# Fewer one-hot column picks, DMA issues moved from SP to ACT, and x turned ahead of the ranks in a three-layer edge network

**Profile.** One profiled execution on the slowest core, in us unless ns is written; L12 is line 12 of the kernel. 1 busy time (PEld: TensorE's weight loads), 2 busy tenths in 40 slices (PEclk: granted clock), 3 DMA queues, 4 the chain that ended last, 5 costly groups with the idle time before them and its releaser, 6 DMA issues.

```text
span 6073.3 us, 94525 instructions
## 1 busy us (share of the span) xinstructions
PE 4486.0 (74%) x25906; PEld 2891.2 (48%) x25906; DVE 3701.0 (61%) x10623; ACT 2443.6 (40%) x7395; POOL 4528.1 (75%) x4719
## 2 busy tenths in 40 slices
PE   3577777777777736888888888853888888888881
PEld 2466566655666633444444444432444444444441
DVE  3233333333333346888888788864888888888886
ACT  1122222222222234555555555533555555555554
POOL 5777777777777777777777777767777777777775
PEclk8788888888888868999999999976999999999995
DMA  5698888888888824444444444432444444444443
GB/s 130 162 229 219 208 211 210 209 210 209 212 210 208 202 71 105 121 120 120 120 120 119 120 119 120 120 98 59 120 119 120 120 120 121 121 121 120 120 120 82
DMA packets 779197, 875.07 MB, mean 144 GB/s; under 512 B 128800, under 2 KB 609525, under 8 KB 778670
## 3 DMA queue, kind: packets, MB, share of 16 engines
q1 hardware_dynamic: 622590, 559.81, 32.9%
q0 software_dynamic: 150304, 304.49, 24.8%
q10 hardware_dynamic: 5776, 4.74, 0.2%
HBM read 536.77 MB, written 331.81 MB: 143 GB/s over the span
## 4 chain that ended last, share of the span: by engine, by line
POOL 47%; PE 24%; issue 23%; DVE 2%; DMA 2%; ACT 1%; SPq 0%; POOLq 0%; DVEq 0%; ACTq 0%
POOL ring_a L450 41%; PE ps L1116 7%; PE ps L1117 7%; PE ps L1127 6%; PE ps L1137 3%; POOL ring_a L417 2%; POOL ad_edges L425 2%; POOL ring_a L391 1%; DMA ring_a<-H_table,src_i 1%; DVE ring_b L923 1%; POOL P_compact L403 1%; ACT ring_a L592 0%; DMA Q_table<-ring_b 0%; PE ps L1082 0%; ACT x_sb L543 0%
## 5 line engine op out<-in xcount | busy, mean ns | idle before, releaser
L450 POOL DMA_INDIRECT ring_a<-H_table,src_i x2784 | 2664.5, 957 | 848.5 <-issue 833.9
L1184 PE MATMUL ps<-work,ring_a 128*128 128x390 bf16 x9576 | 1704.0, 335 | 634.6 <-DVE ring_a L877 634.5
L391 POOL DMA_INDIRECT ring_a<-Q_table,src_i x1563 | 1488.5, 952 | 505.2 <-issue 471.6
L1184 PEld LDWEIGHTS ps<-work,ring_a 128*128 128x128 bf16 x9576 | 905.4, 99 | 1427.7 <-issue 703.7
L792 DVE TENSOR_TENSOR_SCAN work<-tab_flat,work,ps 128x512 f32<-128x512 bf16 x390 | 498.7, 1279 | 1275.8 <-PE ps L1127 1274.2
L1184 PE MATMUL ps<-work,ring_b 128*128 128x390 bf16 x7182 | 1254.0, 329 | 0.0
L923 DVE SCALAR_TENSOR_TENSOR ring_b<-ring_b,gc,ring_a 128x129 f32<-128x129 f32 x3124 | 1096.4, 351 | 155.8 <-ACT ring_a L592 130.1
L1116 PE MATMUL ps<-ident,ring_a 128*128 128x128 f32 x3126 | 710.6, 314 | 490.4 <-issue 468.7
L578 ACT ACTIVATE code<-src_row,code_bias 128x128 int16<-128x128 int32 x2052 | 636.7, 389 | 989.5 <-DVE ring_b L877 927.6
L592 ACT ACTIVATE ring_a<-ring_a,ge 128x129 f32<-128x129 f32 x3126 | 955.3, 390 | 11.4
L1184 PEld LDWEIGHTS ps<-work,ring_b 128*128 128x128 bf16 x7182 | 702.2, 98 | 497.6
(11 more groups left out here) (236 smaller groups left out, 2482.5 us busy)
## 6 DMA issues: line engine op xcount, KB each, us to landing
run_sum<-ring_b SPq DMA_DIRECT2D x346, 585.0 KB, 3.4
work<-P_compact SPq DMA_DIRECT2D x1563, 64.0 KB
tab_flat<-rank_rows SPq DMA_DIRECT2D x194, 512.0 KB
run_max<-ring_b SPq DMA_DIRECT2D x194, 512.0 KB, 4.0
ring_a<-H_table,src_i POOLq DMA_INDIRECT x2784
ring_a<-Q_table,src_i POOLq DMA_INDIRECT x1563
src_row<-in_srcL SPq DMA_DIRECT2D x342, 64.0 KB
H_table<-tab_flat SPq DMA_DIRECT2D x14, 455.0 KB, 4.3
```

The costliest lines, as they stand in the source:

```text
L391: pool.indirect_dma_start(out=q_ring[:, g % RING, j - j0, :], out_offset=None, in_=Q_table, in_offset=bass.IndirectOffsetOnAxis(ap=srcT_i[ ...
L450: pool.indirect_dma_start(out=h_ring[:, g % RING1, j - j0, :], out_offset=None, in_=H_table, in_offset=bass.IndirectOffsetOnAxis(ap=src_i[ ...
L1184: m = tensor.matmul(ps[g % 2][:, 0:3 * W], lhsT=hot_space[c // 4][:, c % 4, k - k0, :], rhs=split[:, k, :, :].rearrange("p s f -> p (s f)" ...
```

**Old kernel.**

| what | before |
|---|---|
| time, median of 3 (lowest to highest) | 6084.27 us (6084.03 to 6084.65) |
| the profiled execution: its own time, its span | 6074.63 us, 6073.3 us |
| mean granted TensorE clock | 0.903 |
| PE, PEld busy | 4486.0 us (74%), 2891.2 us (48%) |
| DVE busy | 3701.0 us (61%) |
| ACT busy | 2443.6 us (40%) |
| POOL busy | 4528.1 us (75%) |
| chain that ended last, by engine | POOL 47%, PE 24%, issue 23%, DVE 2%, DMA 2% |

**Reference program.**

```python
def edge_conv(x, src, dst, W1, b1, W2, b2, W3, b3):          # "the first layer"
    h = x @ W1 + b1
    h_i, h_j = h[dst], h[src]
    m = relu(concatenate([h_i, h_j - h_i], -1) @ W2 + b2)
    m = relu(m @ W3 + b3)
    return relu(segment_max(m, dst, num_segments=6250))

def gat_conv(x, W, att_src, att_dst, bias, src, dst):        # run twice, with self loops added
    h = x @ W
    a_src, a_dst = h @ att_src, h @ att_dst
    e = leaky_relu(a_src[src] + a_dst[dst], 0.2)
    ex = exp(e - segment_max(e, dst)[dst])
    alpha = ex / segment_sum(ex, dst)[dst]
    return segment_sum(alpha[:, None] * h[src], dst) + bias

x = layernorm(x + edge_conv(x, ...))
x = layernorm(x + relu(gat_conv(relu(gat_conv(x, ...)), ...)))
```

**Modification.** Three parts. First, in both attention layers the groups with `g % 3 == 1` are no longer picked by PE: 114 of the 171 full groups per layer keep the pick, and the ninth column of the other 57 is gathered by POOL like the rest. Buffers and semaphores that alternated with `g % 2` alternate with the running number of the pick. Second, in the first layer the broadcasts of ranks and the stores of maxima are issued from ACT and no longer from SP. Third, in the opening stage PE turns x and multiplies by W1 before the matmul that sums the ranks' totals, DVE counts the first batch of rows before the rank chain and the second right behind it, and POOL's first gathers from `Q_table` wait only for the row counts whose space they overwrite.

```diff
-        by_product = [g for g, (j0, j1) in enumerate(groups1) if j1 - j0 == G1 and g >= 2]
+        by_product = [g for g, (j0, j1) in enumerate(groups1) if j1 - j0 == G1 and g >= 2 and g % 3 != 1]
...
-        row_value = totals([g % 2 for g in by_product] * 2, [16] * (2 * NPICK))
+        row_value = totals([i % 2 for i in range(2 * NPICK)], [16] * (2 * NPICK))
...
             # sync: load_windows(g)
                 if g >= RING:
                     sync.wait_ge(placed, last_of[g - RING] + 1)
-                    sync.wait_ge(scan_done, last_of[g - RING] + 1)
-                sync.dma_start(b_ring[:, slot, :, 0:(j1 - j0) * P],
-                               rank_rows[:, j0 * P:j1 * P].unsqueeze(0).to_broadcast([P, 2, (j1 - j0) * P])).then_inc(b_landed[slot], 16)
...
-            for i in range(NQ + 2):
-                if i < NQ and quads[i][1] == 0 and quads[i][0] + AHEAD < NG:
+            for i in range(NQ):
+                if quads[i][1] == 0 and quads[i][0] + AHEAD < NG:
                     load_windows(quads[i][0] + AHEAD)
-                if i >= 2 and last_of[quads[i - 2][0]] == i - 2:
-                    store_max(quads[i - 2][0])
...
             # pool
-            pool.wait_ge(rows_counted, B)
-            gather_q(0)
-            gather_q(1)
+            for g in range(2):
+                k_last = min((g + 1) * G, NB) - 1
+                pool.wait_ge(rows_counted, next(b for b, (k0, k1) in enumerate(batches) if k0 <= k_last < k1) + 1)
+                gather_q(g)
...
             # scalar
-            for i in range(NQ + 2):
+            def load_ranks(g):
+                j0, j1 = groups[g]
+                if g >= RING:
+                    scalar.wait_ge(onto_made, last_of[g - RING] + 1)
+                    scalar.wait_ge(scan_done, last_of[g - RING] + 1)
+                scalar.dma_start(b_ring[:, g % RING, :, 0:(j1 - j0) * P],
+                                 rank_rows[:, j0 * P:j1 * P].unsqueeze(0).to_broadcast([P, 2, (j1 - j0) * P])).then_inc(b_landed[g % RING], 16)
+
+            def store_max(g):
+                j0, j1 = groups[g]
+                scalar.wait_ge(evacuated, last_of[g] + 1)
+                scalar.dma_start(run_max.rearrange("(c p) f -> p c f", p=P)[:, j0:j1, :],
+                                 o_ring[:, g % RING, 0:j1 - j0, :]).then_inc(o_stored[g % RING], 16)
+
+            scalar.wait_ge(ranks_stored, 32)
+            scalar.wait_ge(p_scattered, 16 * NB)
+            for g in range(AHEAD):
+                load_ranks(g)
+            for i in range(NQ + 3):
                 if i < NQ:
                     relu_quad(i)
-                if i >= 2:
+                    if quads[i][1] == 0 and quads[i][0] + AHEAD < NG:
+                        load_ranks(quads[i][0] + AHEAD)
+                if i >= 3 and last_of[quads[i - 3][0]] == i - 3:
+                    store_max(quads[i - 3][0])
+                if 2 <= i < NQ + 2:
                     evacuate(i - 2)
...
             # vector: the block from chunks_loaded to first_rank_i moves behind the folding of the weights
+            count_rows(0)
             vector.wait_ge(chunks_loaded, 48)
...
+            count_rows(1)
...
-                if q % 4 == 3 and q // 4 < B - 1:
-                    count_rows(q // 4)
+                if q % 6 == 5:
+                    count_rows(2 + q // 6)
...
             # tensor
-            tensor.wait_ge(total_made, 1)
-            tensor.matmul(ps[3][:, 0:1], lhsT=tri[:, :], rhs=total[:, 0:1], start=True, stop=True).then_inc(total_summed, 1)
-
             for q, k0 in enumerate(range(0, NB, 4)):      # turns x
...
-            tensor.wait_ge(folded, 2)
-            tensor.wait_ge(pair_made, 3)
+            tensor.wait_ge(rows_made, 1)
             for q, c0 in enumerate(range(0, NP, 512)):    # x @ W1
...
+            tensor.wait_ge(total_made, 1)
+            tensor.matmul(ps[0][:, 0:1], lhsT=tri[:, :], rhs=total[:, 0:1], start=True, stop=True).then_inc(total_summed, 1)
             tensor.wait_ge(h_biased, -(-NP // 512))
+            tensor.wait_ge(folded, 2)
+            tensor.wait_ge(pair_made, 3)
             for q, k0 in enumerate(range(0, NB, 2)):      # the products that make P and Q
...
             # tensor, vector and scalar in the attention layers
-                    if c == 0 and picks[g] >= 2:
+                    if c == 0 and at >= 2:
                         tensor.wait_ge(row_added, at - 1)
...
-                    if g - 1 in picks:
+                    if at:
                         vector.wait_ge(picked, (at - 1) * PIECES + c + 1)
```

More of the change, by code:

```diff
@@ L301, in load_windows @@
                         sync.dma_start(w_ring[:, slot, j + i - j0, :], P_compact[bass.ds(at[i], P), :]).then_inc(w_landed[slot], 16)
[L303 to L307, removed]
             sync.wait_ge(p_scattered, 16 * NB)
@@ L334, in load_src_row @@
                     at = layer * NPICK + picks[g]
-                    if picks[g] >= 2:
+                    if at >= 2:
                         sync.wait_ge(coded, at - 1)
                     j = groups1[g][1] - 1
-                    sync.dma_start(src_row[:, g % 2, :], t["srcL"][j:j + 1, :].to_broadcast([P, P])).then_inc(row_landed[g % 2], 16)
+                    sync.dma_start(src_row[:, at % 2, :], t["srcL"][j:j + 1, :].to_broadcast([P, P])).then_inc(row_landed[at % 2], 16)
                 sync.wait_ge(ad_scattered, 16 * NB * (layer + 1))
@@ L573, in code_of @@
                     at = layer * NPICK + picks[g]
-                    scalar.wait_ge(row_landed[g % 2], row_value[at])
-                    if g - 1 in picks:
+                    scalar.wait_ge(row_landed[at % 2], row_value[at])
+                    if at:
                         scalar.wait_ge(hot_made, at * PIECES)
                     for c in range(PIECES - 1):
-                        scalar.activation(code[:, c, :], src_row[:, g % 2, :], ACT.Identity, bias=code_bias[:, c:c + 1])
+                        scalar.activation(code[:, c, :], src_row[:, at % 2, :], ACT.Identity, bias=code_bias[:, c:c + 1])
                     c = PIECES - 1
-                    scalar.activation(code[:, c, :], src_row[:, g % 2, :], ACT.Identity, bias=code_bias[:, c:c + 1]).then_inc(coded, 1)
+                    scalar.activation(code[:, c, :], src_row[:, at % 2, :], ACT.Identity, bias=code_bias[:, c:c + 1]).then_inc(coded, 1)
                 if layer:
@@ L661, in vector_program @@
             vector.wait_ge(dve.sem, dve.n)
[L663 to L679, removed]
             vector.wait_ge(w_loaded, 16 * 15)
@@ L692, in count_rows @@
                 vector.tensor_reduce(s["s0"][:, k0:k1], below[:, k0:k1, :], AX_X, ALU.add).then_inc(rows_counted, 1)
+            count_rows(0)
+            vector.wait_ge(chunks_loaded, 48)
+            vector.tensor_tensor(fresh[:, 1:BL], chunk_dst[:, 1:BL], chunk_dst[:, 0:BL - 1], ALU.not_equal).then_inc(dve.up(), 1)
+            vector.tensor_tensor(fresh[:, 0:1], chunk_dst[:, 0:1], before[:, :], ALU.not_equal).then_inc(dve.up(), 1)
+            vector.wait_ge(dve.sem, dve.n)
+            vector.tensor_scalar(pair[:, 1, :], fresh[:, :], -BIG, None, ALU.mult).then_inc(pair_made, 1)
+            vector.tensor_tensor_scan(rank[:, :], ones[:, 0:1].to_broadcast([P, BL]), fresh[:, :], 0.0, ALU.mult, ALU.add).then_inc(dve.up(), 1)
+            vector.wait_ge(dve.sem, dve.n)
+            vector.tensor_copy(total[:, 0:1], rank[:, BL - 1:BL]).then_inc(total_made, 1)
+            vector.wait_ge(total_summed, 1)
+            vector.tensor_tensor(total[:, 1:2], ps[0][:, 0:1], total[:, 0:1], ALU.subtract).then_inc(dve.up(), 1)
+            vector.wait_ge(dve.sem, dve.n)
+            by_chunk = rank[:, :].rearrange("p (c e) -> p c e", e=P)
+            vector.tensor_copy(first_rank[:, :], by_chunk[:, :, 0]).then_inc(dve.up(), 1)
+            vector.wait_ge(dve.sem, dve.n)
+            vector.tensor_tensor(pair[:, 0, :].rearrange("p (c e) -> p c e", e=P), by_chunk,
+                                 first_rank[:, :].unsqueeze(2).to_broadcast([P, CB, P]), ALU.subtract).then_inc(pair_made, 1)
+            vector.tensor_scalar(first_rank_i[:, :], first_rank[:, :], total[:, 1:2], -1.0, ALU.add, ALU.add).then_inc(pair_made, 1)
+            count_rows(1)
             for q, k0 in enumerate(range(0, NB, 2)):
@@ L699, in vector_program @@
                                      bias["b2"][:, :].unsqueeze(1).to_broadcast([P, n, F]), ALU.add).then_inc(p_added, 1)
-                if q % 4 == 3 and q // 4 < B - 1:
-                    count_rows(q // 4)
+                if q % 6 == 5:
+                    count_rows(2 + q // 6)
+            assert NB <= 50 and B == 7
             count_rows(B - 1)
@@ L881, in add_parts @@
                     at = layer * NPICK + picks[g]
-                    parts = ps[g % 2][:, 0:3 * W].rearrange("p (s f) -> p f s", s=3)
+                    parts = ps[at % 2][:, 0:3 * W].rearrange("p (s f) -> p f s", s=3)
                     vector.wait_ge(picked, (at + 1) * PIECES)
```

(2 more changed lines are left out.)

**Outcome.** Run time went up by 2.0%.

| what | before | after |
|---|---|---|
| time, median of 8 (lowest to highest) | 6082.63 us (6080.51 to 6084.65) | 6205.80 us (6202.58 to 6211.70) |
| ratio after to before | | 1.0203, 95% interval 1.0192 to 1.0214 |
| the profiled execution: its own time, its span | 6074.63 us, 6073.3 us | 6208.62 us, 6207.4 us |
| mean granted TensorE clock | 0.903 | 0.808 |
| PE, DVE, ACT, POOL busy | 4486.0, 3701.0, 2443.6, 4528.1 us | 3839.4, 3266.2, 2185.9, 4644.9 us |

The change makes the kernel 123 us slower by the medians (interval of the ratio: 117 to 130 us). The spans of the two profiled executions differ by 134.1 us: the one of before lies 8 us under its median, the one of after 3 us over it. What follows from the traces adds up to 134.1 us.

What follows compares the result with a forecast made beforehand. The prediction took POOL's issuing of gathers to pace nearly the whole kernel: 6084 + 144 (114 added gathers) - 12 (opening) - 4 (faster gathers) = 6212 us, range 6198 to 6226 us, with 0.97 on slower by over 0.2%.

Steps and rivals of the forecast that it cites:

- The price of one gather: Attention layers: each POOL gather costs 1.26 us, 957 ns plus about 0.305 us "issue" idle; 114 more give +144 us.
- Reading which engine paces: Nearly whole kernel: POOL paces, 795 gathers per 1000 us, although PE (836.8 us) and DVE (804.8 us) look busier.
- The rival of a pace set by PE and DVE: Attention layers: ring of three slots lets them pace; 114 lighter groups return 4.3 us each, about 5600 us; faster 0.02.
- gathers run faster where DVE does less: Attention layers: gathers run at about 950 ns where VectorE does less, giving back 2 to 6 us, 4 in the sum.
- The opening: Opening stage: products start some 15 us earlier, last held near 82 us by DVE's sixth count; Q's store earlier, -12 us.
- The moved issues: First layer: POOL paces and SP and ACT only feed PE, so moving stores and broadcasts is worth nothing.

**Why the prediction was right, and where its terms were off.**

**The cause.** The kernel is paced by POOL issuing indirect gathers one after the other, and the thinned picks hand POOL 114 gathers more. With the thinned picks alone the kernel took 6219.5 us beside 6078.5, +141 us. With all picks kept and 114 gathers added that nobody reads it took 6221.9 us, +143 us. With the picks thinned and those 114 gathers left out it took 6060.9 us, some 141 us less than the changed kernel. So the time follows the gathers, in both directions, and not the picks.

**The price of one gather, held.** The prediction took 1.26 us per gather from POOL's group on the page: 957 ns busy and about 0.305 us idle marked "issue". After the change it was 958 ns and 0.305, and in the kernel with gathers that nobody reads the added ones stand in the trace with 142.5 / 114 = 1.25 us. The predicted +144 us compare with +141 and +143 in the runs, with intervals of 129 to 150 and 132 to 153 us. The idle part belongs to the price: whoever counts 0.957 us alone arrives at 109 us, outside both.

**Reading which engine paces, held.** PE (84% busy in the middle of an attention layer) and DVE (80%) looked busier than POOL (76%). What gave POOL away was the regular spacing, 795 gathers in 1000 us with only short gaps marked "issue", while DVE waited 96 times for landed rows in about 99 groups (one group has 9 columns and takes 10.1 us). The waits view of the kernel before, 3000 to 4000 us (who waited for whom: total us, times, longest):

```profile
POOL ring_a L450 <- issue: 238.3, 782, 0.3
...
DVE ring_b L901 <- DMA ring_a<-H_table,src_i: 141.1, 96, 3.5
...
POOL ring_a L450 <- DVE ring_b L923: 4.0, 13, 0.3
```

POOL waits 782 times for at most 0.3 us, and the 13 waits that are put down to the ring are no longer than the other gaps, while DVE waits for POOL's rows in nearly every group. After the change DVE's wait grew to 273.8 us of the same 1000: what the picks had cost DVE became idle time. The Trainium skill, page "Perfetto Trace Analysis", section "DMA Instruction — SWDGE (GPSIMD)", says that the profiled end of such a DMA is the end of descriptor generation and not of the data movement. By that reading POOL's 957 ns are work of issuing, and the trace agrees: the row gathers of the opening landed 2.6 us after their issue (median of 39 between 30 and 84 us of the kernel before), long after POOL's 0.94 us, and in the attention layers the 16 DMA engines were busy at a share of only 0.46 to 0.49 while POOL issued without a pause.

**The rival of a pace set by PE and DVE, refuted.** It would have given 5600 us by lightening a third of the groups. PE busy fell by 647 us and DVE busy by 435 us, and none of it showed: with the picks thinned and no gather added the kernel took 6060.9 us, with all picks kept and the rest of the change 6060.7.

**The term "gathers run faster where DVE does less", wrong.** The prediction gave back 2 to 6 us (4 in the sum) for that, a size for which it gave no working. The mean stayed, 957 ns before and 958 after, with a third of the one-hot compares gone (342 picks became 228, seven compares each). Those compares (612 to 614 ns on 896 elements) read one operand from PSUM and one from SBUF, and the gathers under them take their ordinary 0.94 us. Gathers are stretched elsewhere, under DVE instructions with both operands in SBUF. The timeline of the opening of the kernel before:

```profile
39.25 1.89 DVE L664 TENSOR_TENSOR ring_b<-ad_wide 128x1663 f32<-128x1663 int32 x1 [20.37 <-DMA before<-in_dst]
40.10 2.29 POOL L382 DMA_INDIRECT ring_a<-in_dst,row_i  x1 [0.30 <-issue]
...
42.19 3.62 DVE L668 TENSOR_TENSOR_SCAN neg_wide<-ones,ring_b 128x1664 f32<-128x1664 f32 x1
42.70 3.86 POOL L382 DMA_INDIRECT ring_a<-in_dst,row_i  x1 [0.30 <-issue]
```

Two gathers took 2.29 and 3.86 us in place of 0.94, each beginning inside such an instruction. In an attention layer it is the adds of the running sums (line 923 before) that have both operands in SBUF:

```profile
3006.24 0.62 DVE L877 TENSOR_TENSOR ring_a<-code,ps 128x896 bf16<-128x896 int16 x1
3006.33 0.94 POOL L450 DMA_INDIRECT ring_a<-H_table,src_i  x1 [0.30 <-issue]
...
3009.96 0.34 DVE L923 SCALAR_TENSOR_TENSOR ring_b<-ring_b,gc,ring_a 128x129 f32<-128x129 f32 x1
3010.08 1.04 POOL L450 DMA_INDIRECT ring_a<-H_table,src_i  x1 [0.30 <-issue]
```

Over the whole trace of the kernel before, the 630 gathers that begin during a compare alone took 944 ns on average and at most 953, and the 608 that begin during an add alone took 975 ns on average and up to 1080. The change takes compares away and leaves the number of adds at 3124, so nothing was there to give back. The Trainium skill, page "SBUF — State Buffer", section "Who interferes with whom", has this rule: a DVE instruction with two SBUF inputs contends with a GpSimd instruction that reads SBUF, and one with at most one SBUF input outside the two-port modes doesn't. A gather reads its row numbers from an SBUF tile (`row_i`, `src_i`), and the trace agrees on both halves. No run took the adds away to see the mean fall.

**The opening, right in its mechanism, short in its size.** The prediction had the products of P and Q start some 15 us earlier, held near 82 us by DVE's count of the sixth batch, and the store of Q go out 12 us earlier. The products started 15.3 us earlier, and the store went out at 81.8 us, 12.1 us earlier. But POOL's first gather from the stored table came 17.5 us earlier, because the store also landed faster: 12.7 to 12.9 us after its issue in the five runs with the new opening, 17.7 to 18.2 us in the three with the old one. The step that was mis-sized is that the store would take as long to land as before. The likely reason is a second store of SP, of the node bounds, in pieces of 8 bytes. In the old opening it is issued at 104.6 us, while the store of Q is still running, and in the new one at 103.6 us, when Q has landed at 94.7. The windows view of the kernel before, 105 to 113 us:

```profile
105.00:113.00 8.00, 0.90 (x5) 0.50 (x3) 1.64 (x7) 0.00 (x0) 0.12 (x1) 0.50 1.14 42
```

The DMA engines are fully busy there and move only 42 GB/s, which fits small pieces in the way of the large store. The single packets point the same way: of the store's 6272 packets of 512 bytes 98% had moved at 106.0 us, the first 8-byte piece moved at 106.04, the last packet of the store at 107.8, and the landing was known only at 112.1. In the changed kernel the last packet moved at 94.3 and the landing was known at 94.7. So the delay lies where the 8-byte pieces are; that they cause it was argued from the traces and not tried. The opening alone, with all picks and with the issues left on SP, took 6056.5 us beside 6074.0, -17.5 us, so the predicted -12 us was some 5 us short.

**The moved issues, worth nothing, held.** With and without them the kernel took 6056.3 and 6056.5 us. In the first layer POOL paces too by its trace, at 1.25 us per gather, with no gap of over 0.3 us between 200 and 2100 us, while PE stood idle for up to 8.8 us; the chain that ended last, on the page of the profile, runs through PE there (24% of the span), but PE never made POOL wait longer than that. No run changed the number of gathers in that layer. Who issues the other transfers is beside that pace. In the changed kernel's trace the first layer was 5.7 us longer, which I took for their cost. With the issues on SP and on ACT, side by side, it took 2041.6 and 2041.9 us, and an earlier trace of the latter kernel has 2044.3, so the 5.7 us are not shown to be theirs. One difference stays at one place, POOL's wait for the last store of maxima: 11.2 to 11.6 us in the four traces with the stores on SP, 13.0 to 14.9 in the four with them on ACT.

**The sum.** 6084 + 144 - 12 - 4 gave 6212 us, the measured median is 6205.8. The two misses are both on the small terms and pull in opposite ways: the opening gained 17.5 to 18 us and not 12, and the faster gathers (4 us) did not come. That -16 us was predicted for the two together and about -18 came is luck; the large term, +144 against +141 to +143, is not. 144 - 18 = 126 us is what the same sum gives with the measured opening, and 123 us was measured.

**What to carry to other kernels.**

When one engine issues the same instruction at even spacing with only constant "issue" gaps between, its count times its spacing (the gaps included) is the time, however busy other engines look, and moving work onto it costs just that while what is spared elsewhere turns into idle time; that is what held here. Test it in two directions, since each is a few lines: add the pacing instructions with their results thrown away and keep all the rest, and leave them out with the rest changed. And look at what else the queue of a store on the path is given meanwhile: here the store landed 5 us sooner when nothing was issued behind it, so moving it earlier gained more than the shift of its issue (that the one caused the other was not tried).

**What the runs showed of the hardware that was not expected.**

- TensorE's clock had no part in the loss. After the picks were thinned PE stood idle for up to 10.7 us before a pick, in place of 3.8 us, and the granted clock of the stretch from 3000 to 4000 us went from 0.99 to 0.82, that is, from nearly always the upper of its two levels (2.4 GHz) to a mixture with the lower (1.2 GHz), and over the whole kernel the mean matmul of a pick took 394 ns in place of 335 on the first of two buffers (328 in place of 329 on the second). Yet the kernel with picks thinned and no gathers added, at 0.80 in its first attention layer, was as fast as the one with all picks, at 0.96.
- With all picks kept and only the spacing of the groups drawn out by the extra gathers, the clock of the first attention layer fell from 0.98 to 0.91. The same number of matmuls (8386 in that stretch) was spread over 73 us more.
- A gather of POOL is lengthened by a DVE instruction with two operands in SBUF (2.29 and 3.86 us in place of 0.94 beside two long ones, 975 ns on average when it begins during a 351 ns add) and not by one that reads an operand from PSUM (944 ns during the compares).
- The store of 3136 KB landed after 12.7 to 12.9 us when SP issued nothing behind it before it landed, and after 17.7 to 18.2 us when a store of 8-byte pieces was issued 10.7 us behind it. That the second caused it is the likeliest reading and was not tried.
